# Patches loaded as whole rows by depth chunk, the first stream convolved chunk by chunk in five banks, and the tail of the feed-forward layer reordered

### What is the reference?

```python
pe = conv(x, conv_w, stride=14)                    # 588 products per channel
red, win = mean of each window, its 9 patches      # window attention: 1 query, 9 keys
local_out = red + attn(ln(red) @ wq, ln(win) @ wkv) @ proj
cls_out = cls + attn(cls, ln(local_out)) @ ga_proj
h = concat([local_out @ mod_w, cls_out])           # 64 x 5 tokens x 256
h = h + attn0(ln(h))        # weights rounded to a grid of five values
h = h + moe(ln(h))          # 8 experts, the best 2 of them, and a shared one
h = h + attn1(ln(h))        # causal, rotary
z = act_quant(ln(h))        # rows: round(z / max|z| * 127)
g = silu(z @ q(w_gate)) * (z @ q(w_up))            # ternary weights, inner size 1024
h = h + act_quant(g) @ q(w_down)
```

### What was edited?

The patches come as whole rows of each depth chunk: chunk 0 in two pieces (the first two tiles, then the rest), then chunks 1 to 4, one transfer each, 1,105,920 bytes, with both streams; the convolution's weights come in three pieces. Stream A is convolved in 25 steps `cv`, one for each chunk and pair of tiles, in five banks that hold two tiles each; ScalarE empties a bank in one copy. Stream B is still convolved tile by tile, after that. The lists of all engines are written anew. WARM falls from 103 dummy matmuls to 52. GpSimd now makes only the five products of the class token's attention values; their sum is taken by five accumulating matmuls with the identity, in the place of a transpose. The grid of the feed-forward rows is taken of rows from which only the mean has been subtracted; the root goes into the scales later. The maximum of the inner rows is taken by halves, and some of the grids and normalisations go from ScalarE to VectorE.

```diff
 TENSOR_ORDER = steps("""
-    conv.9 conv.0 conv.10 conv.1 conv.3 T.0 conv.2 conv.4 conv.5 T.1 kv.0 T.2 kv.1 T.3 kv.2 conv.8 conv.6 conv.7
-    kv.3 conv.12 sumA.0 conv.11 conv.15 qT.0 T.4 conv.13 T.5 q.0 conv.14 kv.4 T.6 kv.5 T.7 kv.6 T.8 kv.7 kv.8
-    T.9 clsT.0 T.10 conv.16 kv.9 T.11 gq.0 T.12 kv.10 T.13 conv.17 T.14 aggT.0 T.15 kv.11 proj.0 kv.12 T.16 qT.1
-    kv.13 q.1 kv.14 loT.0 kv.15 T.17 kv.16 mod.0 kv.17 lnloT.0 xT0.0 qkv0.0 qkv0.1 aggT.1 proj.1 loT.1 mod.1
-    lnloT.1 yT0.0 ao0.0 gs.0 xT0.1 qkv0.2 qkv0.3 xTm.0 pT.0 gv.0 rt.0 gu.0 fold.0 gu.1 sumB.0 cls.0 gu.2 hT.0
-    gu.3 hT.1 yT0.1 gu.4 ao0.1 dn.0 xT0.2 hT.2 dn.1 qkv0.4 hT.3 xTm.1 dn.2 rt.1 gu.5 dn.3 gu.6 hT.4 gu.7 yT0.2
-    dn.4 hT.5 ao0.2 hT.6 gu.8 dn.5 gu.9 xT1.0 hT.7 xTm.2 dn.6 qkv1.0 hT.8 rt.2 qkv1.1 dn.7 cgu.0 dn.8 hT.9 cgu.1
-    dn.9 cT.0 cgu.2 cT.1 cgu.3 cdn.0 cdn.1 cT.2 xT1.1 cgu.4 qkv1.2 cT.3 cdn.2 qkv1.3 cT.4 cdn.3 cdn.4 yT1.0
-    cfo.0 ao1.0 xT1.2 qkv1.4 xTq.0 ff.0 yT1.1 ao1.1 ff.1 yT1.2 ao1.2 fT.0 xTq.1 fT.1 ff.2 ff.3 xTq.2 ff.4 ff.5
-    fd.0 fT.3 fT.2 fd.1 fT.4 fT.5 fd.2
+    cv.0 cv.1 cv.2 cv.3 cv.5 cv.4 cv.6 cv.7 cv.10 cv.8 cv.11 cv.15 cv.12 cv.16 cv.20 cv.17 cv.21 conv.10 cv.22
+    cv.13 cv.9 conv.9 T.0 cv.18 cv.14 cv.23 conv.12 T.1 cv.19 T.2 cv.24 conv.15 T.3 conv.11 sumA.0 kv.0 conv.13
+    T.4 kv.1 conv.14 kv.2 qT.0 T.5 kv.3 q.0 kv.4 T.6 kv.5 T.7 kv.6 T.8 kv.7 T.9 kv.8 T.10 kv.9 clsT.0 conv.16
...
-    cfo.0 ao1.0 xT1.2 qkv1.4 xTq.0 ff.0 yT1.1 ao1.1 ff.1 yT1.2 ao1.2 fT.0 xTq.1 fT.1 ff.2 ff.3 xTq.2 ff.4 ff.5
-    fd.0 fT.3 fT.2 fd.1 fT.4 fT.5 fd.2
...
+    qkv1.4 yT1.1 ao1.1 ff.1 yT1.2 xTq.1 ao1.2 ff.2 ff.3 fT.0 fT.1 xTq.2 ff.4 ff.5 fd.0 fT.2 fT.3 fd.1 fT.4 fT.5
+    fd.2
...
 WARM = {
-    ("xT0", 0): 14, ("qkv0", 0): 2, ("qkv0", 2): 2, ("aggT", 1): 8, ("proj", 1): 10, ("loT", 1): 2,
-    ("mod", 1): 3, ("lnloT", 1): 1, ("ao0", 0): 2, ("xT1", 2): 10, ("qkv1", 4): 2, ("xTq", 0): 1, ("xTq", 1): 3,
-    ("fg", 0): 2, ("fg", 1): 3, ("fg", 4): 2, ("yT1", 1): 4, ("yT1", 2): 19, ("ao1", 1): 2, ("ao1", 2): 2,
-    ("fd", 0): 1, ("fd", 1): 3, ("fT", 3): 5,
+    ("cv", 1): 3, ("xTm", 0): 11, ("xT0", 2): 2, ("xT1", 0): 2, ("xT1", 2): 9, ("yT1", 1): 5, ("yT1", 2): 11,
+    ("fg", 1): 2, ("fT", 2): 7,
...
+    if kind == "cv":
+        return i % 5
...
-            def load_x(g):
-                cols = slice(X_LOADS[g] * P, X_LOADS[g + 1] * P)
-                for v in range(2):
-                    sp.dma_start(xs[:, :, v, cols], xmain[:, :, v, cols]).then_inc(ld_x[g], 16)
-            for k, cs in enumerate((slice(0, 2), slice(2, CK))):
-                for v in range(2):
-                    sp.dma_start(xs[:, cs, v, 0:P], xmain[:, cs, v, 0:P]).then_inc(ld_x0[k], 16)
-            load_x(1)
-            load_x(2)
-            load_x(3)
+            sp.dma_start(xs[:, 0, :, 0:2 * P], xmain[:, 0, :, 0:2 * P]).then_inc(ld_xfirst, 16)
+            sp.dma_start(xs[:, 0, :, 2 * P:NPATCH * P], xmain[:, 0, :, 2 * P:NPATCH * P]).then_inc(ld_x[0], 16)
+            for c in range(1, CK):
+                sp.dma_start(xs[:, c, :, :], xmain[:, c, :, :]).then_inc(ld_x[c], 16)
             sp.dma_start(tw[:, :, W_KV:W_P], tokw[:, :, W_KV:W_P]).then_inc(ld_tkv, 16)
-            load_x(4)
...
+            def conv_chunk(n):
+                c, k = n // 5, n % 5
+                b = claim("cv", n) if c == 0 else k
+                if n == 0:
+                    te.wait_ge(ld_xfirst, 16)
+                if n == 1 or (c and k == 0):
+                    te.wait_ge(ld_x[c], 16)
+                if k == 0 and c != 2 and c != 4:
+                    te.wait_ge(ld_cw[(c + 1) // 2], 16)
+                tiles = range(2 * k, min(2 * k + 2, NPATCH))
+                for t in tiles:
+                    cols = slice(t % 2 * C, (t % 2 + 1) * C)
+                    for v in range(2):
+                        last = te.matmul(bank[b][v * NB:(v + 1) * NB, cols], xs[:, c, v, t, 0, :], cw_sb[:, c, :],
+                                         start=(c == 0 and t % 2 == 0),
+                                         stop=(c == CK - 1 and t == tiles[-1]))
+                if c == CK - 1:
+                    last.then_inc(full[b], 1)
             def conv(i):
-                w, t = i // NPATCH, i % NPATCH
                 b = claim("conv", i)
-                if t:
-                    te.wait_ge(ld_x[max(g for g, first in enumerate(X_LOADS) if first <= t)], 32)
                 for c in range(CK):
-                    if t == 0 and c in (0, 2):
-                        te.wait_ge(ld_cw[c // 2], 16)
-                        te.wait_ge(ld_x0[c // 2], 32)
                     for v in range(2):
-                        last = mm(bank[b][v * NB:(v + 1) * NB, 0:C], xs[:, c, v, t, w, :], cw_sb[:, c, :], c, CK)
+                        last = mm(bank[b][v * NB:(v + 1) * NB, 0:C], xs[:, c, v, i - NPATCH, 1, :], cw_sb[:, c, :], c, CK)
...
+                if j < 2:
+                    te.wait_ge(y_ready[layer], TOKENS[j][-1] + 1)
+                    for i, t in enumerate(TOKENS[j]):
+                        last = te.transpose(bank[b][:, i * P:(i + 1) * P], y[:, t, :], ident)
+                else:
+                    te.wait_ge(cval_ready, layer + 1)
+                    for s in range(T):
+                        last = mm(bank[b][:, 0:P], cprod[:, s, :], ident, s, T)
...
             cmain = cw.rearrange("(c p) n -> p c n", p=CP)
-            ac.dma_start(cw_sb[:, 0:2, :], cmain[:, 0:2, :]).then_inc(ld_cw[0], 16)
-            ac.dma_start(cw_sb[:, 2:CK, :], cmain[:, 2:CK, :]).then_inc(ld_cw[1], 16)
+            for n, cs in enumerate((slice(0, 1), slice(1, 3), slice(3, CK))):
+                ac.dma_start(cw_sb[:, cs, :], cmain[:, cs, :]).then_inc(ld_cw[n], 16)
...
+            def conv_pair(k):
+                b = filled("cv", k)
+                n = 2 if k < 4 else 1
+                copy(pe[:, 2 * k:2 * k + n, :], bank[b][:, 0:n * C].rearrange("p (t n) -> p t n", t=n)).then_inc(free[b], 1)
...
-                link(po.tensor_tensor(cprod[:, :, :].rearrange("p s (h d) -> p s h d", d=HD), v, pr, ALU.mult))
-                for s in range(1, T):
-                    last = po.tensor_tensor(y[:, T - 1, :], cprod[:, 0, :] if s == 1 else y[:, T - 1, :], cprod[:, s, :],
-                                            ALU.add)
-                    if s < T - 1:
-                        link(last)
-                last.then_inc(y_ready[layer], 1)
+                if layer:
+                    po.wait_ge(full[bank_of("yT0", 2)], TURN["yT0", 2] + 1)
+                po.tensor_tensor(cprod[:, :, :].rearrange("p s (h d) -> p s h d", d=HD), v, pr, ALU.mult
+                                 ).then_inc(cval_ready, 1)
...
+                po.tensor_scalar(fx[0:r, 3, col], fx[0:r, 0, col], wsc[0:r, 2:3], rstd[0:r, i:i + 1], ALU.mult, ALU.mult
+                                 ).then_inc(tscale_ready, 1)
+                link(po.tensor_scalar(fx[0:r, 2, col], fx[0:r, 0, col], wsc[0:r, 3:4], rstd[0:r, i:i + 1], ALU.mult, ALU.mult))
...
+            def trunk_norm(j):
+                ln_norm(("at1", j), xn[0:ROWS[j], j, :], h[0:ROWS[j], j, :], ROWS[j]).then_inc(xn_at1[j], 1)
+            def centre(j):
+                r, i = ROWS[j], LN["ffn", j]
+                ve.wait_ge(var_ready, i + 1)
+                link(ve.tensor_scalar(xn[0:r, j, :], h[0:r, j, :], mv[0:r, i, 0:1], None, ALU.subtract))
             def grid_tokens(j):
                 r = ROWS[j]
                 col = slice(j, j + 1)
-                ve.wait_ge(xn_ready["ffn"], SCALAR_COUNT["nf", j])
                 link(ve.tensor_reduce(amax[0:r, col], xn[0:r, j, :], AX.X, ALU.max, apply_absolute_value=True))
-                link(ve.tensor_scalar(amax[0:r, col], amax[0:r, col], 1.0 / 127.0, 1e-5 / 127.0, ALU.mult, ALU.max))
+                link(ve.tensor_scalar(amax[0:r, col], amax[0:r, col], 1.0 / 127.0, 1e-5 / 127.0 * EPS ** 0.5, ALU.mult, ALU.max))
...
+            def ff_max(k):
+                j, half = k // 2, k % 2
+                r = ROWS[j]
+                read("fu", k)
+                link(ve.tensor_reduce(hmx[0:r, k:k + 1], hm[0:r, j % 2, half * 512:(half + 1) * 512], AX.X, ALU.max,
+                                      apply_absolute_value=True))
...
+                link(ve.tensor_scalar(hsize[0:r, col], hmx[0:r, 2 * j:2 * j + 1], hmx[0:r, 2 * j + 1:2 * j + 2], 1.0 / 127.0,
+                                      ALU.max, ALU.mult))
+                link(ve.tensor_tensor(hsize[0:r, col], hsize[0:r, col], least[0:r, col], ALU.max))
...
+            def ff_grid(k):
+                j, half = k // 2, k % 2
                 r = ROWS[j]
                 ac.wait_ge(hq_ready, VECTOR_COUNT["fs", j])
-                for half in range(2):
-                    o = hm[0:r, j % 2, half * 512:(half + 1) * 512]
-                    ac.activation(o, o, ACT.Identity, bias=magic[0:r, 0:1], scale=fx[0:r, 6, j:j + 1]).then_inc(hs_ready, 1)
+                o = hm[0:r, j % 2, half * 512:(half + 1) * 512]
```

(129 more changed lines are left out.)

21 lines of the change are left out of this document (9 added, 12 removed).

### What did one profiled run look like?

How to read it: one execution, slowest core, us unless ns; L and a number is a source line. 1 busy time by engine, 2 the same in 40 slices (tenths; PEclk the granted TensorE clock), 3 DMA queues, 4 the chain that set the end, 5 groups by cost and what they waited for, 6 DMA issues and landing times.

```text
span 212.4 us, 3374 instructions
## 1 busy us (share of the span) xinstructions
PE 195.1 (92%) x1141; PEld 122.9 (58%) x1143; DVE 123.1 (58%) x320; ACT 110.8 (52%) x249; POOL 73.1 (34%) x155
## 2 busy tenths in 40 slices
...
GB/s 159 222 210 212 234 220 295 396 393 94 3 0 2 0 28 404 423 185 0 3 0 0 2 0 5 0 0 0 0 0 3 0 3 2 0 0 0 3 25 39
DMA packets 10474, 18.92 MB, mean 89 GB/s; under 512 B 850, under 2 KB 8154, under 8 KB 9690
## 3 DMA queue, kind: packets, MB, share of 16 engines
...
## 4 chain that ended last, share of the span: by engine, by line
PE 70%; DMA 9%; SPq 7%; POOL 4%; ACT 4%; issue 2%; DVE 2%; DVEq 0%; POOLq 0%; ACTq 0%
PE bank L413 57%; DMA x_sb<-in_xk 9%; PE bank L430 7%; SPq L372 5%; PE bank L418 4%; SPq L380 1%; PE bank L638 1%; POOL rstd L1021 1%; ACT prod L975 1%; POOL y_sb L1049 1%; SPq L376 1%; PE bank L705 1%; POOL kvb L1047 1%; DVE stats L1119 1%; ACT L960 1%
## 5 line engine op out<-in xcount | busy, mean ns | idle before, releaser
L413 PE MATMUL bank<-cw_sb,x_sb 120*64 120x256 f32 x360 | 44.2, 401 | 8.5 <-DMA x_sb<-in_xk 8.5
L413 PEld LDWEIGHTS bank<-cw_sb,x_sb 120*64 120x64 f32 x360 | 28.3, 144 | 22.8 <-issue 13.9
L1020 POOL TENSOR_SCALAR veps<-mv 128x1 f32<-128x1 f32 (+1 forms) x35 | 9.5, 272 | 72.7 <-DVE mv L1120 72.5
L413 PE MATMUL bank<-tw,lnT 128*128 128x512 f32 x72 | 34.0, 597 | 0.0
L430 PE MATMUL bank<-ones 128*128 128x128 f32 x206 | 27.6, 279 | 2.9 <-ACT lnloT L756 1.2
L430 PEld LDWEIGHTS bank<-ones 128*128 128x128 f32 x206 | 25.2, 192 | 6.0 <-issue 1.6
L742 ACT ACTIVATE pe<-bank 128x256 f32<-128x256 f32 (+1 forms) x27 | 9.9, 370 | 28.6 <-PE bank L413 24.6
L413 PE MATMUL bank<-gu_sb,pe 128*128 128x512 f32 (+1 forms) x80 | 24.6, 496 | 0.0
L1021 POOL TENSOR_TENSOR rstd<-veps,nhalf 128x1 f32<-128x1 f32 (+1 forms) x35 | 21.9, 625 | 2.9
L1119 DVE BATCH_NORM_STATS2 stats<-pe 128x6 f32<-128x256 f32 x18 | 7.5, 418 | 24.6 <-ACT pe L742 24.4
L742 ACT ACTIVATE kvb<-bank 128x512 f32<-128x512 f32 (+1 forms) x23 | 13.2, 574 | 13.9 <-PE bank L413 12.6
(11 more groups left out here) (206 smaller groups left out, 316.2 us busy)
## 6 DMA issues: line engine op xcount, KB each, us to landing
...
gu_sb<-in_moe_gu SPq DMA_DIRECT2D x2, 1024.0 KB, 17.3
...
tw<-in_tokw SPq DMA_DIRECT2D x1, 1024.0 KB, 17.3
...
```

The lines of the kernel that those rows point to most:

```text
L413: return te.matmul(o, l, r, start=(c == 0), stop=(c == n - 1))
L1020: link(po.tensor_scalar(veps[0:r, i:i + 1], mv[0:r, i, 1:2], EPS, None, ALU.add))
```

### How fast was the old version?

| what | us |
|---|---|
| time, median of 3 runs | 214.55 (213.98 to 215.58) |
| time of the profiled execution | 214.3 |
| its span | 212.4 |
| busy: TensorE, VectorE, ScalarE, GpSimd | 195.1, 123.1, 110.8, 73.1 |
| granted TensorE clock, mean | 0.999 |
| waits of TensorE for patches | 8.5 |

### Did it help?

The edit cost 4.6% of the run time.

The changed kernel takes 224.56 us (median; 224.06 to 225.21), the kernel before, measured beside it, 214.59 us: a ratio of 1.046, 95% interval 1.041 to 1.051. It is 10 us slower. Times are medians; executions in a slower state, with a lower granted clock, are left out.

What follows compares the result with a forecast made beforehand. TensorE was taken to bound the kernel: work 167.5, class products 2.1, fillers 13.9, first-piece idle 6 and other idle 9 make 198.5 us of span; 2 us above that is 200.5, and 4 given back makes 204.5, between 197 and 212.

Steps and rivals of the forecast that it cites:

- the rate: Patch load: whole rows come near the weights' 396 GB/s, so 5.5 MB take about 14 us instead of 25.
- this way to the other side: Patch load: rows still at 214 GB/s, last chunk some 26 us after first request, about 220 us; slower by over 1%: 0.09.
- 7 us of standing still in place of 3: TensorE during a slow patch load: its 14 earlier items take 14 us, then it waits 7 us instead of 3.
- the class sums on TensorE: Near the end: eight products net add 2.1 us, but about 2 us of GpSimd adds leave the chain.
- rows that are only centred: Near the end: centring rows without waiting for the root shortens each grid by another microsecond or so.
- The dummies: TensorE fillers, products of ones issued before waits: from 103 to 52 products, 104 passes, 13.9 us.
- 167.5 + 2.1: TensorE work without fillers: about 167.5 us that must be done, plus 2.1 us for class-sum products.
- 15 us of idle time: TensorE idle time: 6 us kept for the first piece, the other 8.8 us left at 8 to 9.
- 4 us more given back: Allowance on the total: some fillers stood in real waits the new order may not fill; 4 us added.

### Why was the prediction wrong?

**The main cause.** The changed kernel is 10 us slower because its first stage waits for bytes. Every tile of stream A needs all five depth chunks of the patches, half of each chunk belongs to stream B and is of no use yet, and chunks in 120 partitions come at 218 to 237 GB/s. So the first finished tile waits for all of the 5.5 MB, until 33.4 us, and ScalarE and VectorE with it. With the rows padded to 128, and nothing else changed, the patches came at 400 to 417 GB/s and the kernel took 209.73 us; with 120 rows kept but stream A's bytes sent first it took 215.60, against 222.47 for the same order of steps with whole chunks.

**The step that failed: the rate.** The prediction held that short pieces kept the patches at 210 to 234 GB/s and that whole rows would come near the 396 of the weights, in 14 us. The pieces grew from 512 to 1,536 bytes to several thousand and the rate did not move. The kernel before, its short pieces kept but its rows padded to 128, loaded its patches at 309 to 387 GB/s. What set the weights apart in the trace was mainly their 128 partitions, and only in a smaller part the length of their pieces. The Trainium skill, in DMA: Bandwidth & Descriptors, "Rules for kernel authors", asks for 128 partitions where the most bandwidth is wanted; these runs agree, with about 220 against 400 GB/s. Why 120 partitions cost nearly half was not tried.

**What the slow rate cost.** The prediction named this way to the other side and priced it at 220 us; the time is 224.56. It reckoned with 7 us of standing still in place of 3, where the waits grew from 8.5 to 14.6, and it counted waits alone. A better count is the work done when the last patches are there, in passes (two to an f32 matmul). Before: 160 convolution passes, 8 of transposes, 12 of keys and values, at 35.76 us. After: 108 convolution passes, at 33.42. At 0.119 us a convolution pass (21.5 us over 180), 0.19 a transpose pass (11.6 over 60) and 0.47 a key pass (33.9 over 72) that is 26.2 us of work against 12.9: 13.3 us less, 2.3 us earlier, so 11.0 us behind. The next 24 passes took 5.39 us in place of 2.81, 2.6 us more. Together that is 13.6 us, and the last transpose before the second layer came 13.9 us later. That the two agree so well is partly luck: between the two points the new lists issue 7.7 us fewer dummy matmuls (6.2 against 13.9), and against that TensorE idles 3.7 us more (6.2 against 2.5) and has two steps more to do, 1.2 us, and one class sum, 1 us; some 2 us are not accounted for. From that transpose to the end, all the runs with the new orders took 30.9 us.

**The clock was a second, smaller cost.** The granted clock was 0.50 from 33.4 to 38.8 us, the lower of its two levels (1.2 GHz), after TensorE had stood still for 3.35 us; stream A's passes took 28.6 us and stream B's equal ones 21.5. The Trainium skill, in TensorE: Matmul & The Clock Gate, "What's actually happening", says that the throttled clock is the default and that activity releases it; the trace agrees with that drop. While bytes are awaited a lower clock is hidden, though: the 24 slow passes at 22.09 us (4.49 us) were done 0.67 us before the next chunk came. With dummy matmuls in the waits the clock stayed at 1.00 and the kernel took 223.00 us, 1.6 less by the medians; from the first pass on the last chunk to the last transpose before the second layer it took 2.1 us less. So in that pair of executions the clock cost some 2 us of the 10; what the padded rows gained holds this cost too.

**What held, and how far.** The prediction took about 2 us off the chain near the end for the class sums on TensorE, and a microsecond or so for each grid from rows that are only centred. From the last transpose before the second layer the rest is 4.0 us shorter (34.95 to 30.94), but two steps of TensorE (0.44 and 0.81 us) have only moved ahead of it. From the next point with the same steps of TensorE left it is 1.3 us shorter (27.96 to 26.64). The class sum gave 1.1 us near the end: from the start of GpSimd's products to the end of what TensorE makes of them it was 3.8 us before (189.04 to 192.88) and is 2.8 (201.09 to 203.87). The centred rows and the halved maxima were not measured apart. The dummies came to 14.3 us, forecast 13.9. With fast patches the whole change is worth having, but little: 2.1 us, 209.73 against 211.82 us with 128 rows in both kernels. The forecast of 204.5 us would have lain 5 us below that too, as its other terms were small: the sum took TensorE's work without dummies as 167.5 + 2.1 = 169.6 us; in the run with 128 rows it was 187.1 less 14.3, 172.8. It left 15 us of idle time, with 4 us more given back; there were 20.8 (207.9 less 187.1).
